# Constant bf16 products in TensorE's pauses, and one comparison per key tile in the ranking

**Profiler page.** One profiled execution on the slowest core, in us unless ns is written; L12 is line 12 of the kernel. 1 busy time (PEld: TensorE's weight loads), 2 busy tenths in 40 slices (PEclk: granted clock), 3 DMA queues, 4 the chain that ended last, 5 costly groups with the idle time before them and its releaser, 6 DMA issues. The chain is left out here.

```text
span 856.6 us, 17730 instructions
## 1 busy us (share of the span) xinstructions
PE 655.2 (76%) x5739; PEld 370.7 (43%) x5818; DVE 647.3 (76%) x1936; ACT 483.9 (56%) x1020; POOL 445.9 (52%) x799
## 2 busy tenths in 40 slices
PE   5953497578988897897897897897897898631992
PEld 4752274233443443443443443443444454631671
DVE  4369131697999999999999999999999983684231
ACT  4347033267765776676676676676676675353231
POOL 4406575075888886554554455455455450025663
PEclk9975599699998999999999999999999999655897
DMA  8700511466000521400300400300300004101514
GB/s 265 312 1 29 144 48 38 121 210 109 2 2 1 118 92 57 79 2 2 79 2 2 80 2 2 71 10 2 75 6 2 2 1 153 46 10 49 142 36 119
DMA packets 48754, 54.06 MB, mean 63 GB/s; under 512 B 4996, under 2 KB 37812, under 8 KB 48404
## 3 DMA queue, kind: packets, MB, share of 16 engines
q1 hardware_dynamic: 45268, 46.37, 19.8%
q0 software_dynamic: 3392, 6.51, 2.4%
HBM read 27.52 MB, written 19.84 MB: 55 GB/s over the span
## 5 line engine op out<-in xcount | busy, mean ns | idle before, releaser
L1783 DVE MAX8 top<-W1s 128x8 f32<-128x1024 f32 (+7 forms) x256 | 194.4, 760 | 8.9
L1088 ACT ACTIVATE W2s<-PS 128x512 f32<-128x512 f32 x288 | 168.9, 595 | 51.3 <-PE PS L1150 48.5
L1785 DVE MATCH_REPLACE8 W1s<-top,W1s 128x1024 f32<-128x1024 f32 (+7 forms) x256 | 190.0, 742 | 0.0
L1150 PE MATMUL PS<-arena 128*128 128x256 bf16 (+7 forms) x896 | 182.1, 284 | 8.7 <-issue 4.3
L1798 DVE CUSTOM_DVE_ANT_0 larger<-PS,GAIN 128x512 bf16<-128x512 f32 (+7 forms) x256 | 108.6, 448 | 23.2 <-PE PS L1150 13.7
L1150 PE MATMUL PS<-W2s,VA 128*9 128x128 f32 x2304 | 111.3, 276 | 12.3 <-ACT W2s L1088 11.2
L1096 ACT ACTIVATE GAIN<-PS 128x512 f32<-128x512 f32 (+4 forms) x176 | 91.4, 519 | 35.3 <-DVE mx L1798 20.8
L1150 PEld LDWEIGHTS PS<-arena 128*128 128x128 bf16 (+1 forms) x896 | 86.2, 110 | 47.3 <-issue 3.5
L692 POOL DMA_INDIRECT BACK<-arena x74 | 70.3, 951 | 42.4 <-issue 19.3
L1150 PE MATMUL PS<-ident_b,BIAS 128*128 128x512 bf16 x210 | 81.1, 386 | 2.3 <-ACT W2s L1088 2.0
L811 POOL CAST mh<-mx 128x4 bf16<-128x4 f32 x64 | 12.9, 201 | 133.0 <-DVE mx L1798 132.7
(11 more groups left out here) (201 smaller groups left out, 1165.2 us busy)
## 6 DMA issues: line engine op xcount, KB each, us to landing
arena<-stacks SPq DMA_DIRECT2D x32, 192.0 KB
W1s<-in_L_ffn_W_dram SPq DMA_DIRECT2D x2, 2048.0 KB, 8.8
big<-big SPq DMA_DIRECT2D x32, 128.0 KB, 2.3
stacks<-arena SPq DMA_DIRECT2D x8, 384.0 KB, 2.8
XS<-arena SPq DMA_DIRECT2D x2, 1290.0 KB, 11.8
XNI<-BACK SPq DMA_DIRECT2D x8, 256.0 KB, 4.0
stacks<-arena SPq DMA_DIRECT2D x8, 256.0 KB, 3.1
arena<-XS SPq DMA_DIRECT2D x14, 129.0 KB, 2.7
```

The costliest lines, as they stand in the source:

```text
L1088: act.activation(PROB[n % 4], PS[:, 4 + n % 2, :], ACT.Exp, scale=HD ** -0.5).then_inc(prob_ready, 1)
L1150: return pe.matmul(out_, lhsT, rhs, start=start, stop=stop, skip_group_check=True)
L1783: dve.max(top8[:, :], kv).then_inc(top_step, 1)
L1785: dve.match_replace(kv, top8[:, :], kv, TAKEN).then_inc(top_step, 1)
```

**Timings so far.**

| | before |
|---|---|
| median of 3 runs | 858.42 us (857.46 to 860.47) |
| the profiled execution | 858.43 us, span 856.6 us |
| busy over the span | PE 655.2, DVE 647.3, ACT 483.9, POOL 445.9 us |
| router, ranking and scatters, pass 0 and pass 1 | about 46 to 97 us and 734 to 793 us |
| experts, pass 0 and pass 1 | about 97 to 150 us and 793 to 846 us |
| granted clock of TensorE, 740 to 750 us, 760 to 770 us, 800 to 820 us | 0.50, 0.50, 0.99 |

**Reference program.**

```python
def _route(tokens, router_w):            # 2048 tokens, 8 experts
    capacity = int(math.ceil(T / E * 1.25))            # 320
    probs = softmax(tokens @ router_w.T)
    top1_idx, top1_prob = argmax(probs), max(probs)
    order = lexsort((-top1_prob, top1_idx))            # ties: the earlier token first
    ...                                                # place of each token in its expert
    return where(pos_in_group < capacity, top1_idx, 0)
for e in range(E):
    h = relu(tokens @ W1[e] + b1[e]); y = h @ W2[e] + b2[e]
    out = out + where(final_e == e, y, 0)
```

**Change tried.**

`keep_busy` issues products of two bf16 identity constants, 512 columns each, into a PSUM bank that the next real products overwrite. It is called at four kinds of place on TensorE's queue, each ahead of a wait: 8 products before each group of transposes of pass 1's layer norm, 8 before the first logits of pass 0, 14 before the counts, and 28 before the first expert's transposes (both passes). In the ranking, one comparison "at most" now covers the tile's own columns and the later ones; TIED marks ties with tokens that are not later (its own included), and TensorE adds it with a column of minus ones instead of ones. The steps that build `base`, `diff` and `rsuf` move from before the first comparison to behind the first TIED.

```diff
--- before.py
+++ after.py
@@ -133,6 +133,10 @@
 ALWAYS = EGROUPS[0][1]
 EGROUPS += [(e, TOKENS + (e - 1) * CAP, [P, P, EREST]) for e in range(1, EXPERTS)] + [(0, 0, [P] * _first)]
 ROW = D + 1
+
+
+BUSY_ROWS, BUSY_ROUTE, BUSY_LOAD = 8, 14, 28
+
 LOADS = [g for k in range(len(EGROUPS) - TAIL) for g in ([TAIL + k, k] if k < TAIL else [TAIL + k])]
 FILL_A = 20
 FILL_B = SLOTS // P - FILL_A
@@ -198,8 +202,9 @@
         ident_b = sb("ident_b", [P, P], BF16)
         ident4_b = sb("ident4_b", [P, HPI, P], BF16)
         ones = sb("ones", [P, P])
-        later = sb("later", [P, P])
+        not_later = sb("not_later", [P, P])
         ones_b = sb("ones_b", [P, 1], BF16)
+        minus_b = sb("minus_b", [P, 1], BF16)
         expert_m8 = sb("expert_m8", [P, EXPERTS])
         pow16 = sb("pow16", [P, EXPERTS])
         slot_base = sb("slot_base", [P, EXPERTS])
@@ -628,6 +633,7 @@
 
             step(pool.memset(ones[:, :], 1.0))
             step(pool.memset(ones_b[:, :], 1.0))
+            step(pool.memset(minus_b[:, :], -1.0))
             step(pool.memset(ident[:, :], 0.0))
             step(pool.memset(eps[:, :], LN_EPS))
             step(pool.memset(zero[:, :], 0.0))
@@ -641,8 +647,8 @@
             settle()
             step(pool.affine_select(out=ident[:, :], in_=ident[:, :], pattern=[[-1, P]], compare_op=ALU.not_equal,
                                     fill=1.0, base=0, channel_multiplier=1))
-            step(pool.affine_select(out=later[:, :], in_=ones[:, :], pattern=[[1, P]], compare_op=ALU.is_gt,
-                                    fill=0.0, base=0, channel_multiplier=-1))
+            step(pool.affine_select(out=not_later[:, :], in_=ones[:, :], pattern=[[-1, P]], compare_op=ALU.is_ge,
+                                    fill=0.0, base=0, channel_multiplier=1))
             settle()
             step(pool.tensor_copy(ident_b[:, :], ident[:, :]))
             for h in range(HPI):
@@ -1167,9 +1173,15 @@
                             if c % 4 == 3:
                                 ins.then_inc(ps_ready, 1)
 
+            def keep_busy(bank, times):
+                for _ in range(times):
+                    mm(PS[:, bank, :], ident_b[:, :], ident4_b[:, :, :].rearrange("p a q -> p (a q)"))
+
             def transposes(k, g):
+                b = bk.fill(pe, ("xT", k, g))
+                if k == 4:
+                    keep_busy(b, BUSY_ROWS)
                 pe.wait_ge(xn_ready, TILES * k + 4 * g + 4)
-                b = bk.fill(pe, ("xT", k, g))
                 for a in range(4):
                     ins = pe.transpose(PS[:, b, P * a:P * a + P], XN[:, 4 * g + a, :], ident[:, :])
                 ins.then_inc(ps_ready, 1)
@@ -1258,15 +1270,17 @@
                     if g == 0:
                         k = bk.fill(pe, ("logits", f))
                         continue
-                    if f == 0:
+                    if f == 0 and g == 1:
+                        keep_busy(k, BUSY_ROWS)
                         after_act("small")
                     after_act(("xT", k_ln, g - 1))
                     for t in range(4 * g - 4, 4 * g):
                         ins = mm(PS[:, k, EXPERTS * t:EXPERTS * t + EXPERTS], XNT[:, P * t:P * t + P], rwT[:, :])
                 ins.then_inc(ps_ready, 1)
 
+                k = bk.fill(pe, ("counts", f))
+                keep_busy(k, BUSY_ROUTE)
                 pe.wait_ge(onehot_ready, f + 1)
-                k = bk.fill(pe, ("counts", f))
                 mm(PS[:, k, 0:2 * P], ones[:, :], og[:, :, :, :].rearrange("p a t e -> p (a t e)")).then_inc(ps_ready, 1)
 
                 pe.wait_ge(skey_ready, f + 1)
@@ -1288,7 +1302,7 @@
                                  j == 0 and t == RANKED[c][0], False)
                     ins.then_inc(above_read, 1)
                     pe.wait_ge(tied_ready, n + 1)
-                    mm(PS[:, banks[RANK_OF[j]], j:j + 1], TIED[n % 2], ones_b[:, :], False, True).then_inc(tied_read, 1)
+                    mm(PS[:, banks[RANK_OF[j]], j:j + 1], TIED[n % 2], minus_b[:, :], False, True).then_inc(tied_read, 1)
                     if j + 1 == RANKED[RANK_OF[j]][1]:
 
                         pe.wait_ge(above_read, n + 1)
@@ -1298,8 +1312,10 @@
 
                 def gx(g):
                     e, s0, rows = EGROUPS[g]
+                    k = bk.fill(pe, ("gx", f, g))
+                    if g == TAIL:
+                        keep_busy(k, BUSY_LOAD)
                     pe.wait_ge(group_loaded[g], 16 * (1 + (rows[-1] < P)) * (f + 1))
-                    k = bk.fill(pe, ("gx", f, g))
                     for a, r in enumerate(rows):
                         ins = pe.transpose(PS[:, k, P * a:P * a + r], XG[0:r, ETILE[g] + a, :], ident[0:r, 0:r])
                     ins.then_inc(ps_ready, 1)
@@ -1627,11 +1643,6 @@
                 last = slice(EXPERTS - 1, EXPERTS)
                 dve.tensor_scalar(used[:, f:f + 1], ovp[:, last], ovr[:, last], float(CAP), ALU.add, ALU.add
                                   ).then_inc(used_ready, 1)
-                pick(base, over_tiles(slot_base[:, :]))
-                pick(over, over_tiles(ovp[:, :]))
-                step(dve.tensor_tensor(diff, over, base, ALU.subtract))
-                do(dve.tensor_tensor(rsuf[:, :], suffix, later_count[:, :], ALU.subtract))
-
                 def positions(c):
                     a, b = RANKED[c]
                     ts = slice(a, b)
@@ -1654,15 +1665,18 @@
                         dve.wait_ge(below_ready, (TILES - 1) * ((n - 3) // TILES) + min((n - 3) % TILES + 1, TILES - 1))
                     own = skey[:, j:j + 1]
 
-                    if j < TILES - 1:
-                        dve.tensor_scalar(ABOVE[n % 3][:, P * (j + 1):TOKENS], KR[:, P * (j + 1):TOKENS], own, None, ALU.is_le)
-                    dve.tensor_scalar(ABOVE[n % 3][:, P * j:P * j + P], KR[:, P * j:P * j + P], own, None, ALU.is_lt
+                    dve.tensor_scalar(ABOVE[n % 3][:, P * j:TOKENS], KR[:, P * j:TOKENS], own, None, ALU.is_le
                                       ).then_inc(above_ready, 1)
                     if n >= 2:
                         dve.wait_ge(tied_read, n - 1)
                     dve.scalar_tensor_tensor(out=TIED[n % 2], in0=KR[:, P * j:P * j + P], scalar=own,
-                                             in1=later[:, :], op0=ALU.is_equal, op1=ALU.mult
+                                             in1=not_later[:, :], op0=ALU.is_equal, op1=ALU.mult
                                              ).then_inc(tied_ready, 1)
+                    if j == 0:
+                        pick(base, over_tiles(slot_base[:, :]))
+                        pick(over, over_tiles(ovp[:, :]))
+                        step(dve.tensor_tensor(diff, over, base, ALU.subtract))
+                        do(dve.tensor_tensor(rsuf[:, :], suffix, later_count[:, :], ALU.subtract))
                     if j and RANK_OF[j - 1] != RANK_OF[j]:
                         positions(RANK_OF[j - 1])
                 positions(len(RANKED) - 1)
```

**Outcome.** Faster: a run takes 0.81% less time than it did.

| | before | after |
|---|---|---|
| median | 858.10 us (856.83 to 860.92, 17 runs) | 850.92 us (848.91 to 856.81, 17 runs) |
| ratio | | 0.9919, 95% interval 0.9905 to 0.9933 |
| the profiled execution | 858.43 us, span 856.6 us | 849.51 us, span 846.7 us |
| PE busy over the span | 655.2 us | 681.6 us |

The change makes the kernel about 7 us faster. A ratio here is taken against executions of the kernel before beside the changed one, and it differs from the quotient of the two medians by up to 0.0012.

A forecast was written before the change was run, and what follows sets the result against it. TensorE at the lower clock bounds the experts' start; VectorE bounds the ranking, then GpSimd's scatter queue. Gains of 3 + 2.5 + 1.6 + 1 + 1.5 + 0.7, about 10.3 us, less 1, gave 849 us, between 844.5 and 854.5.

The forecast's parts named there:

- the start of the experts: First expert's transposes, W1 and first W2 products: clock mostly still up after a 2 to 4 us pause; 3 and 2.5 us saved.
- layer norm and logits: Logits products before routing, kept at the upper clock: about 1.6 us off in pass 1, 1 us in pass 0.
- a discount of 1 us: Taken off the summed gain for constant products that end late where the clock is down: 1 us.
- The main cause: Both FFN passes: constant products on TensorE keep its clock up; eight W1 products took 4.63 us at lower, 2.32 at upper.
- Ranking: VectorE's comparisons before the seventh scatter: one comparison saves 0.14 us a tile, 1.5 us in pass 1, 0.7 in pass 0.
- The way to a slower kernel: Clock falls anyway; 14 and 28 products delay counts and first expert by 6 us together, about 861 us; slower: chance 0.03.
- 0.43 us each at half clock: Estimated time of one 512-column constant product on TensorE at the lower clock, before the first expert: 0.43 us.
- its 12 us: Time the 28 constant products before the first expert need at half clock, less once the clock rises: about 12 us.

**Why the prediction of 849 us held, and where its terms were wrong.**

The prediction was 849 us, between 844.5 and 854.5; the median is 850.92 us. That it came within 2 us is in part luck, as errors cancelled: the start of the experts was put 2.7 us too high, layer norm and logits 1.6 us too low, and a discount of 1 us was taken for constant products that end late. The measured terms are those of one profiled execution, which is 1.4 us faster than the median; the medians differ by 7.2 us, where 9.3 were predicted.

**The main cause** was named rightly: constant products that TensorE works through in its pauses keep its clock up. In pass 1 it was granted 1.00 from 735 to 749 us, over logits and key rows, where the kernel before had 0.50 from 739 to 752 us and 0.62 over its key rows. With the products alone, on the old ranking, the kernel took 851.4 us (0.9906 of before, 0.9879 to 0.9933); with the new ranking alone it took 858.2 us (1.0002, 0.9988 to 1.0017). All of the gain that can be measured is theirs. The largest part that the traces show is layer norm and logits, 4.2 us; with the new ranking, the 14 products before the counts are worth 2.6 us by the ratios.

**Layer norm and logits, predicted 1.6 us in pass 1 and 1 in pass 0: too low.** The stretch from the layer norm's first addition to the copy of the logits became 2.56 and 1.63 us shorter. The logits alone fell from 3.42 to 1.90 us in pass 1. The rest lies ahead of them: at the lower clock the four transposes of each of the last three groups took 1.08 to 1.11 us, now 0.60 to 0.66, and held up ScalarE's copy and, behind it, the standard deviations that VectorE waited for (2.02 us for the last of them in pass 1, now 1.56); the prediction counted TensorE's own time only.

**Start of the experts, predicted 3 and 2.5 us, because the clock would outlast a pause of 2 to 4 us: this step failed.** The pause was 2 us and the clock fell right after it, from 1.00 (784 to 785 us) to 0.50 (786 to 787 us). Pass 1's eight W1 products took 4.01 us, near the 4.63 measured at 0.50, and the experts became 1.6 and 1.2 us shorter in the trace. Even that is not shown to be the products' work. Without the 28 the kernel took 851.4 us, ratio 0.9922 beside 0.9919; and in two kernels with no constant product at all the experts were 0.3 and 0.8, and 1.2 and 0.5 us, shorter than before (pass 1 and pass 0). The runs with all three counts set point to the pause: with 28 products it was 1.6 to 2.9 us in three kernels, and the W1 products took 4.01 to 4.63 us in every pass; with 36 it shrinks to 0.1 us, the same W1 products take 2.42 us in both passes, the experts are 3.2 and 2.9 us shorter than before, and the kernel takes 847.7 us (0.9861). The 3 us were there, but 28 products don't reach them. The 36 have four executions, 845.0 to 849.4 us.

**Ranking, predicted 1.5 and 0.7 us from VectorE's shorter chain: right in the trace of the whole change, wrong as a term of its own.** The stretch from the copy of the logits to the last scatter became 1.47 and 0.72 us shorter. But VectorE bounds it only if the key rows are there, and the prediction took them to be. With the four steps moved and no constant products, VectorE stood 1.03 us for them, and the stretch was 38.85 us against 38.89 in pass 1. What makes them early is the 14 products before the counts, which the prediction gave nothing: without them the transposes of the keys took 3.62 us instead of 1.96 and the kernel 852.5 us (0.9949), 2.6 us more than the whole change by the ratios.

**The discount of 1 us for constant products that end late: too large in the trace of the change, near in another.** In pass 0 the clock did fall while the 14 ran (0.59 from 52 to 56 us), they took 4.87 us instead of 3.18 and TensorE's counts started about 0.8 us late, but VectorE, busy with the keys meanwhile, waited 0.53 us for them, against 0.40 before. In the execution with 36 products before the experts, where everything ahead of them is as in the change, that wait was 1.23 us.

**The way to a slower kernel**, constant products that hold up the counts and the first expert by 6 us together, did not come about. The counts were held up in pass 0 as just said, and the first expert was not: in pass 1 its transposes start 5.03 us after the last scatter's issue with 36 products, 4.94 us with 28 and 4.93 in the kernel before.

The constant products and the clock go together in the router of pass 1: 1.00 with all of them (735 to 749 us), 0.50 in the kernel without any (738 to 757 us). Pass 0 fits less well: with them the clock was at 0.50 from 52 to 55 us although TensorE's records are full. The constant products themselves start closer together at the higher clock. At 1.00, 14 products of pass 1 took 3.18 us from the first start to the last end, which is 13 steps of 0.215 us (2.80 us) and one record of 0.38 us. At 0.50, in pass 0 of the kernel with 36 products before the experts, they start 0.43 us apart: eight steps, from 54.60 to 58.02 us. So the prediction's 0.43 us each at half clock is what was measured there. The 28 products did not need its 12 us, because the clock was not down all the time: they took 8.92 us in pass 0 (mean 0.69) and 8.62 us in pass 1 (0.71).

**What to carry to other kernels.**

Idle time of TensorE had a price here that the idle rows don't show: work behind the pauses ran at half the clock (granted 0.50 over pass 1's last 16 logits products, which took 3.42 us against 1.90 at 1.00), and what waited on that work waited longer (VectorE 1.03 us for key rows in the kernel with no constant products, ScalarE for four transposes of 1.1 us against 0.6). Look at the granted clock of each short stretch, and size filler work so that it reaches the next real work; filler that stops 2 us short lost most of its worth here (W1 products of 4.01 us in pass 1, and of 2.42 where it stops 0.1 us short). Hold a single trace against other kernels before an edit is given a stage's microsecond: the experts' stretch moved by up to 1.2 us with no edit to it. And when one chain is shortened, ask which other input of its first instruction arrives next; the steps taken off VectorE's chain here left it waiting 1.0 us for key rows.

**What the runs showed of the hardware that was not expected.**

The clock fell while TensorE's records were full. Four windows of 4 us, first two of the kernel before and then two of the kernel after, over pass 0's transposes and logits and what follows them:

```profile
48.00:52.00 4.00, 4.00 (x28) 4.00 (x26) 0.42 (x2) 2.46 (x3) 0.00 (x0) 0.67 0.00 0
52.00:56.00 4.00, 0.92 (x5) 0.82 (x4) 2.36 (x9) 0.31 (x1) 0.00 (x0) 0.50 0.00 0
```

```profile
48.00:52.00 4.00, 4.00 (x35) 3.59 (x34) 0.98 (x4) 2.45 (x3) 0.00 (x0) 0.98 0.00 0
52.00:56.00 4.00, 4.00 (x13) 1.59 (x11) 3.20 (x13) 0.31 (x1) 0.00 (x0) 0.59 0.00 0
```

Before, the clock fell in a stretch that TensorE's records filled, but a pause of 1.79 us lay ahead of it, up to 46.8 us. After, there was no such pause: the records are full from 44 us on, and the clock still fell, later, in the constant products behind the logits, and was up again by 56 us (1.00 from 56 to 60 us). What made it fall there stays open. At the first expert of pass 1 after the change, the clock was at 1.00 from 784 to 785 us and at 0.50 from 786 to 787 us, though the pause had ended at 784.67. So in these rows the stretch that shows the low clock is not the one with the pause.

The second surprise is the spread. With the constant products, executions of the same kernel lie up to 8 us apart (848.9 to 856.8 us), and the slower ones have the lower mean clock (0.920 to 0.935 at 853.5 us and above, 0.936 to 0.940 below); before, they lay within 4.1 us (5.0 us in another set of 17).
